# Moving the lower split of W2, the order of two ScalarE steps and a queue of row loads in a graph transformer kernel

### What does this kernel compute?

```python
def _linear_attn(x, Wq, Wk, Wv, Wo, bo):
    q = softmax(split(x @ Wq) * scale, axis=-1)
    k = softmax(split(x @ Wk) * scale, axis=-2)
    v = split(x @ Wv)
    context = einsum('bhnd,bhne->bhde', k, v)
    out = einsum('bhnd,bhde->bhne', q, context)
    return merge(out) @ Wo + bo

def _forward(x, ...):
    for i in range(4):
        h = _layernorm(x, ln1_g[i], ln1_b[i])
        x = x + _linear_attn(h, Wq[i], Wk[i], Wv[i], Wo[i], bo[i])
        h = _layernorm(x, ln2_g[i], ln2_b[i])
        x = x + (gelu(h @ W1[i] + b1[i]) @ W2[i] + b2[i])
    return x

# then, for each token, the two experts with the largest gates:
#   x = x + g1 * expert_1(xn) + g2 * expert_2(xn)
xn = _layernorm(x)
x = x + gnn(xn, edge_index) + mix(xn) ; ...
```

### What was edited?

Three things are changed.

- In each mixer layer VectorE makes the lower part of W2 (two halves) after it has made the lower part of `mo`, ahead of the first addition of the mix product; before, one half stood ahead of the step `cx` and the other behind it.
- ScalarE applies the normalisation to both parts of group 0 (`h_apply` 0 and 1) before it copies the first transposed pair (`h_upper` 0); before, the order was apply 0, copy 0, apply 1, copy 1. TensorE has eight filler matmuls behind the first transpose instead of four.
- In the return stage both loads of a tile are issued by SyncE on its queue, one behind the other, and count on one semaphore; before, the second one was issued by GpSimd on its queue with a semaphore of its own.

```diff
--- before.py
+++ after.py
@@ -560,7 +560,7 @@
     def chunk_landed(k):
 
         b = k % (UB * UG)
-        return s[f"rw{b}"], (8 * NUN + 16 * len(range(b, NT, 4)) if b < 4 else past.get(f"rw{b}", 0)) + 16 * (k // (UB * UG) + 1)
+        return s[f"rw{b}"], (16 * (NUN // 2) if b < 4 else past.get(f"rw{b}", 0)) + 16 * (k // (UB * UG) + 1)
 
     def chunk_used(k):
 
@@ -633,7 +633,6 @@
                             ("cg_ld0", "w1_ld", 48 + 4 * NCG), ("cg_ld1", "w2_ld", 64 + 4 * NCG), ("cg_ld2", "msg_ld1", 4 * NCG), ("cg_ld3", "xin_ld", 32),
                             ("rw5", "gat0", 16 * GC * NCG + 16 * NUN), ("rw6", "gat1", 16 * GC * NCG + 16 * NUN), ("ch_used", "bc_ps", NL * NG),
                             ("yo_st0", "rw0", 0), ("yo_st1", "rw1", 0), ("yo_st2", "rw2", 0), ("yo_st3", "rw3", 0),
-                            ("cg2_ld0", "rw0", 8 * NUN), ("cg2_ld1", "rw1", 8 * NUN), ("cg2_ld2", "rw2", 8 * NUN), ("cg2_ld3", "rw3", 8 * NUN),
                             ("cg_used", "d_add", GT * NL * NG), ("tr_hi", "q_hi", 3 * NG * NL)):
         s[new], past[new] = s[old], value
 
@@ -950,7 +949,8 @@
 
             if t >= 4:
                 sp.wait_ge(s["cg_used"], past["cg_used"] + t - 3)
-            sp.dma_start(cg_rows(t, 0)[0:TP], ytok[t * TP:(t + 1) * TP, :]).then_inc(s[f"cg_ld{t % 4}"], 16)
+            for k in range(2):
+                sp.dma_start(cg_rows(t, k)[0:TP], ytok[k * N + t * TP:k * N + (t + 1) * TP, :]).then_inc(s[f"cg_ld{t % 4}"], 16)
 
         for i in range(4):
             sp.wait_ge(s[f"yo_st{i}"], past[f"yo_st{i}"] + 16 * (NUN // 2))
@@ -1177,10 +1177,6 @@
             scatter(u)
         for i in range(4):
             pool.wait_ge(s[f"yo_st{i}"], past[f"yo_st{i}"] + 16 * (NUN // 2))
-        for t in range(NT):
-            if t >= 4:
-                pool.wait_ge(s["cg_used"], past["cg_used"] + t - 3)
-            pool.dma_start(cg_rows(t, 1)[0:TP], ytok[N + t * TP:N + (t + 1) * TP, :]).then_inc(s[f"cg2_ld{t % 4}"], 16)
         with pool.If(rest_flag(pool) == 1):
             for j in range(GT):
                 pool.wait_ge(s[f"t1_st{j}"], 32 * NG)
@@ -1610,7 +1606,7 @@
             keep_warm(12)
             for p in range(2):
                 turn_h(l, 0, p)
-                keep_warm((4, 3)[p])
+                keep_warm((8, 3)[p])
             mix_up(l, 0, 0)
             mix_up(l, 0, 1)
             for g in range(NG):
@@ -2265,8 +2261,9 @@
             w2_upper(l)
             act.wait_ge(s["mo_ps"], l + 1)
             nc.scalar.activation(mo[0][:, :, :], b_bank.rearrange("p (h d) -> p h d", h=H), ACT.Copy).then_inc(s["mo_hi"], 1)
+            for part in range(2):
+                h_apply(l, 0, part)
             for p in range(2):
-                h_apply(l, 0, p)
                 h_upper(l, 0, p)
             mix_hidden(l, 0, 0)
             for g in range(NG):
@@ -2897,11 +2894,9 @@
                 me(nc.vector.tensor_scalar(ta[:, f, :], t_bank[:, f * D:(f + 1) * D], lng[:, l, 0, f:f + 1], lnb[:, l, 0, f:f + 1], ALU.mult, ALU.add))
             me.join(dve)
             dve.nop().then_inc(s["ta_go"], 1)
-            w2_lower(l, 0)
             dve.wait_ge(s["cx_ps"], l + 1)
             nc.vector.tensor_tensor(cx[:, :, :], a_bank[:, 0:H * P].rearrange("p (h c) -> p h c", h=H),
                                     blocks[:, :].unsqueeze(1).to_broadcast([P, H, P]), ALU.mult).then_inc(s["cx_go"], 1)
-            w2_lower(l, 1)
             dve.wait_ge(s["mo_hi"], l + 1)
             nc.vector.tensor_tensor(mo[1][:, :, :], b_bank.rearrange("p (h d) -> p h d", h=H), mo[0][:, :, :], ALU.subtract).then_inc(s["mo_lo"], 1)
 
@@ -2928,11 +2923,12 @@
                 dve.wait_ge(s["w1_hi"], 2 * l + h + 1)
                 nc.vector.scalar_tensor_tensor(w1[1][:, h, :], w1r[:, h, :], lng[:, l, 1, h:h + 1], w1[0][:, h, :], ALU.mult, ALU.subtract).then_inc(s["w1_lo"], 1)
 
-        def w2_lower(l, h):
-
-            dve.wait_ge(s["w2_hi"], 2 * l + h + 1)
-            half = slice(4 * h, 4 * h + 4)
-            nc.vector.tensor_tensor(w2[1][:, half, :], w2r[:, half, :], w2[0][:, 4 * h:4 * h + 4, :], ALU.subtract).then_inc(s["w2_lo"], 1)
+        def w2_lower(l):
+
+            for h in range(2):
+                dve.wait_ge(s["w2_hi"], 2 * l + h + 1)
+                half = slice(4 * h, 4 * h + 4)
+                nc.vector.tensor_tensor(w2[1][:, half, :], w2r[:, half, :], w2[0][:, 4 * h:4 * h + 4, :], ALU.subtract).then_inc(s["w2_lo"], 1)
 
         def up_bias(l):
 
@@ -3129,6 +3125,7 @@
             for h in range(H):
                 keep_context(l, NG - 1, h)
             mix_matrix(l)
+            w2_lower(l)
             mix_add(l, 0, 0)
             mix_add(l, 0, 1)
             h_stats(l, 0, 0)
@@ -3530,9 +3527,8 @@
             before = (g - 1) * GT
             for j in range(GT):
                 t = g * GT + j
-                dve.wait_ge(s[f"cg_ld{t % 4}"], past[f"cg_ld{t % 4}"] + 16 * (t // 4 + 1))
+                dve.wait_ge(s[f"cg_ld{t % 4}"], past[f"cg_ld{t % 4}"] + 32 * (t // 4 + 1))
                 me.link(dve, nc.vector.scalar_tensor_tensor(zt(t), cg_rows(t, 0)[0:TP], m12[:, 0, t:t + 1], zt(t), ALU.mult, ALU.add))
-                dve.wait_ge(s[f"cg2_ld{t % 4}"], past[f"cg2_ld{t % 4}"] + 16 * (t // 4 + 1))
                 nc.vector.scalar_tensor_tensor(zt(t), cg_rows(t, 1)[0:TP], m12[:, 1, t:t + 1], zt(t), ALU.mult, ALU.add).then_inc(s["cg_used"], 1)
                 if g and j == 0:
                     row_scales(g - 1)
```

### What does the profiler show before the change?

One profiled execution on the slowest core, in us unless ns is written; L12 is line 12 of the kernel. 1 busy time (PEld: TensorE's weight loads), 2 busy tenths in 40 slices (PEclk: granted clock), 3 DMA queues, 4 the chain that ended last, 5 costly groups with the idle time before them and its releaser, 6 DMA issues. The chain is left out here.

```text
span 2742.0 us, 47381 instructions
## 1 busy us (share of the span) xinstructions
PE 2375.8 (87%) x16074; PEld 2217.7 (81%) x16074; DVE 1833.8 (67%) x4657; ACT 1399.5 (51%) x3080; POOL 1285.5 (47%) x1446
## 2 busy tenths in 40 slices
PE   7788999899989998996997699767787888888898
PEld 6668998899889988896777699756676788888798
DVE  5666877777767776665776565486766666665665
ACT  4335665455545664554653444442243555554787
POOL 1203553354425552565875356416665566665100
PEclk9999999999999999998995699978897999999899
DMA  5201112111211111224324445456663366665011
GB/s 112 62 17 47 45 45 66 42 44 43 74 32 47 45 52 40 57 59 109 93 71 125 133 141 162 110 174 183 168 176 111 108 173 194 177 188 174 24 36 31
DMA packets 150534, 259.77 MB, mean 95 GB/s; under 512 B 39687, under 2 KB 94896, under 8 KB 150169
## 3 DMA queue, kind: packets, MB, share of 16 engines
q0 software_dynamic: 51504, 150.65, 20.1%
q1 hardware_dynamic: 98792, 106.09, 13.2%
HBM read 219.82 MB, written 36.83 MB: 94 GB/s over the span
## 5 line engine op out<-in xcount | busy, mean ns | idle before, releaser
L1035 POOL DMA_INDIRECT gat<-table,srcT x400 | 415.2, 1038 | 341.9 <-DVE m L2960 200.2
L1203 POOL DMA_INDIRECT x_rows<-table,srcT x392 | 401.3, 1024 | 252.5 <-issue 91.8
L669 PE MATMUL pa<-w,act 128*125 128x256 f32 x2400 | 359.7, 288 | 17.7 <-DVE act L2717 15.8
L669 PE MATMUL pb<-hT,w 128*128 128x378 f32 (+1 forms) x1920 | 336.1, 311 | 6.7 <-ACT gf L2096 5.0
L669 PEld LDWEIGHTS pa<-w,act 128*125 128x125 f32 x2400 | 314.6, 187 | 22.6 <-DVE act L2717 20.0
L669 PEld LDWEIGHTS pb<-hT,w 128*128 128x128 f32 x1920 | 286.2, 189 | 10.1 <-issue 5.0
L2096 ACT ACTIVATE gf<-pb,b1s 128x378 f32<-128x378 f32 (+1 forms) x320 | 165.6, 518 | 129.3 <-PE pb L669 89.7
L2717 DVE TENSOR_TENSOR act<-gf,act 128x378 fp32r<-128x378 f32 (+1 forms) x320 | 153.8, 483 | 102.1 <-ACT act L2099 61.9
L2405 ACT ACTIVATE gf<-pb,bne 128x378 f32<-128x378 f32 (+1 forms) x214 | 129.7, 606 | 127.3 <-remote 44.6
L669 PE MATMUL pa<-fw,actb 128*125 128x256 f32 x1200 | 173.9, 287 | 14.1 <-DVE actb L3737 9.2
L669 PEld LDWEIGHTS pa<-fw,actb 128*125 128x125 f32 x1200 | 158.9, 191 | 16.5 <-DVE actb L3737 11.0
(11 more groups left out here) (553 smaller groups left out, 5969.4 us busy)
## 6 DMA issues: line engine op xcount, KB each, us to landing
e<-in_L_ffn_W_dram SPq DMA_DIRECT2D x40, 512.0 KB, 5.0
spill<-m SPq DMA_DIRECT2D x80, 170.0 KB
msg<-spill SPq DMA_DIRECT2D x40, 340.0 KB
fraw<-in_L_ffn_W_dram SPq DMA_DIRECT2D x32, 256.0 KB
w1r<-in_L_mix_W_dram SPq DMA_DIRECT2D x7, 1024.0 KB, 4.9
gat<-table,srcT POOLq DMA_INDIRECT x400
x_rows<-table,srcT POOLq DMA_INDIRECT x392
table<-trow SPq DMA_DIRECT2D x25, 224.0 KB
```

The source lines that it names most:

```text
L669: mm = nc.tensor.matmul(ps, lhs(l), rhs(r), start=first and n == 0, stop=last and n == 2)
L1035: pool.indirect_dma_start(out=gat[:, i % 2, c, :], out_offset=None, in_=table0, in_offset=bass.IndirectOffsetOnAxis(ap=srcT[:, i * GC + c: ...
L1203: pool.indirect_dma_start(out=x_rows[:, n % UB, c, :].bitcast(F32), out_offset=None, in_=table1, in_offset=bass.IndirectOffsetOnAxis(ap=sr ...
```

### What were the times without the change?

| what | value |
|---|---|
| median of 3 runs | 2743.76 us |
| lowest, highest | 2736.82, 2747.11 us |
| the profiled execution, its own time | 2743.76 us |
| its span | 2742.0 us |
| TensorE matmul busy | 2375.8 us (87%) |
| VectorE busy | 1833.8 us (67%) |
| ScalarE busy | 1399.5 us (51%) |
| GpSimd busy | 1285.5 us (47%) |
| granted TensorE clock, mean | 0.937 |
| chain that ended last: TensorE, VectorE, ScalarE | 31%, 6%, 2% of the span |

### What was expected?

The prediction put both places on the path: the four layer heads, where TensorE waits on VectorE and ScalarE, and the return stage's start, where VectorE waits for rows. 2743.8 + 7.3 - 2.2 = 2748.9 us, given as 2749, range 2739 to 2760.

### What happened to the run time?

The kernel now needs 0.52% more time.

| | before | changed |
|---|---|---|
| median | 2744.38 us | 2759.44 us |
| lowest to highest, 11 runs each | 2733.42 to 2752.17 | 2749.79 to 2767.75 |
| ratio, 95% interval | | 1.0052 [1.0033, 1.0070] |
| profiled execution | 2743.76 us | 2747.2 us |
| GpSimd busy | 1285.5 us | 1268.6 us |

The changed kernel is about 0.5% slower, some 14 us. The two profiled executions differ by only 3.4 us, so their ends can't be subtracted: the last stretch, which the change doesn't touch, happened to take 893.5 us (1848.5 to 2742.0) in the one and 884.3 us (1861.1 to 2745.4) in the other. Stretches that begin and end at the same instructions can be compared.

What follows compares the result with a forecast made beforehand.

Steps and rivals of the forecast that it cites:

- The step on the loads: Start of the return stage: both loads back to back on SyncE's queue remove most of VectorE's second wait, about 2.2 us gained.
- The rival named in the prediction: Return stage: load pairs late in each of five tile groups, 12.5 us more, 2763.6 us; chance of any slower end 0.13.
- The step on the layer heads: Head of each of four mix layers: 0.65 + 1.17 = 1.82 us later per layer, 7.3 us for four.
- The two halves of W2's lower part: Layer head: 2.44 us of work in a 1.79 us free stretch on VectorE puts the first addition 0.65 us later.
- ScalarE's copy of the first transposed pair: Layer head: first `hT` copy, behind the second normalisation, begins 1.17 us later, and the steps following it move with it.
- Taking the W2 halves away from their old place: Layer head: gains next to nothing, as they ran in VectorE time that was waiting for other engines anyway.
- The eight fillers: Layer head, TensorE: the four more filler matmuls fit into the longer gap; no time was added for them.
- the likeliest case: Whole kernel: time within half a per cent of before, chance 0.82.

### Why the sum missed the cost of the loads

**The main cause.** Of the about 14 us (2744.38 to 2759.44 us, ratio 1.0052 [1.0033, 1.0070]) the return stage makes 8.8 us: it takes 82.8 us instead of 74.0. Both loads of a tile (125 rows of 1 KB each) now come over SyncE's queue, at 119 GB/s with a DMA share of 0.34, so the pair of 250 KB that a tile needs arrives every 2.17 us, and VectorE waits 14.8 us in 17 places where it waited 5.4 us in two. Before, one load of each pair ran on that queue and the other on GpSimd's, the two together moved 161 GB/s at a share of 0.54, and VectorE waited for no pair after the first. The other 5.4 us are in the four layer heads, judged below. With the loads alone moved, the stage took 82.8 us and the kernel 1.0037 [1.0015, 1.0059] of before; with every load cut into 112 and 13 rows on the same queue the rate was 153 GB/s, the stage 73.8 us and the kernel, with the rest of the change in it, at 1.0017 [0.9995, 1.0039].

What limits such a load is how its 125 rows are cut over the DMA engines. In a stretch where the queue never ran empty, a share of 0.34 is about that of five of the sixteen engines (5/16 is 0.31), and the packets say the same: five small packets go with each load of 125 rows, and 29 with the same rows cut into 112 and 13. That each small packet ends one engine's part of a load, and that both loads of a pair sat on the same five engines, is inferred: the trace doesn't name the engines, but the share did not double when the queue held both. The Trainium skill has the rule for this in DMA: Bandwidth & Descriptors, section "Why a DMA increments its semaphore by 16 and not by 1": a DMA from SyncE or ScalarE is cut over the largest number of engines up to 16 that divides the slowest dimension of both its sides, and takes the lowest-numbered ones. That gives 5 for 125 rows, 16 for 112 and 13 for 13, and the small packets (5, and 29 for the cut pair) and the shares of 0.34 and 0.55 agree with it. The same page, in "Rules for kernel authors", holds that spreading DMAs over several issuing engines brings no bandwidth. For these loads the measurement decides otherwise, 161 GB/s with both queues against 119 GB/s with one. But no run here shows that a second queue adds bandwidth of itself: GpSimd's queue cut the same 125 rows in another way (packets of some 4 KB, not 1 KB), and one queue alone moved 153 GB/s once the load was cut.

**The step on the loads: wrong in sign.** The prediction read the second of two waits at the start of the stage (2.96 us, then 2.49 us for the partner on GpSimd's queue) and booked 2.2 us of it as gain from putting the loads back to back, with a ring of four slots to hide the rest. (Where the other 0.3 us of the 2.49 stay, it didn't say.) That second wait did go, but the first grew from 2.96 to 4.02 us, and 16 of the 24 tiles behind it were waited for too, 0.7 us each on the mean. The step failed because it asked when the first load lands and not at what rate one queue delivers. A ring of four slots doesn't hide a rate of 2.17 us a pair from a consumer that takes 1.37 us a tile in a burst of five. The consumer's rate stood in the trace of before, where the additions of one tile follow those of the last by 1.37 us (1782.16 to 1783.53 us); the queue's rate was never asked for. One load takes half of 2.17 us there, 1.08 us, so one a tile stays under 1.37 us and two do not. The average over the stage would not have warned either: before, VectorE took 2.2 us a tile, other work included, about what the one queue delivers. Little of a wait inside a burst was given back by the pause behind it: the waits for rows grew by 9.4 us, the stage by 8.8. The term was booked as -2.2 us and measured +8.8 us.

**The rival named in the prediction** was that the pairs come late again and again: 12.5 us more for the stage, 2763.6 us in all. It came true in kind, with 8.8 us for the stage and 2759.44 us in all, but not for its reason: it blamed the table stores in the same queue and one wait for each five tiles. The waits were there from the second tile on, at 1784.73 us, while SyncE issued the first table store at 1801.20 us, behind the loads of the twelfth tile; and with the loads cut by rows the stage took 73.8 us with the stores still in that queue.

**The step on the layer heads: right in mechanism, a third too large.** The prediction had 1.82 us a layer, 7.3 us for four; the traces show 1.36 us a layer, 5.4 us, the same in every layer. With the changed heads and the return stage as before the kernel took 1.0019 [0.9992, 1.0045] of before: where 5.4 us would put it, though the interval holds 1.0 as well.
- The two halves of W2's lower part, now behind the subtraction that makes the lower part of `mo`: 0.65 us forecast, 0.28 us measured to the start of the first normalisation, and 0.30 us by the kernel that leaves them at their old place (14.34 instead of 14.64 us). This is the term that was too large. Back to back the two took 2.35 us instead of 2 x 1.22, and they started at 1058.14 us, 0.09 us before the subtraction's nominal end (1057.54 + 0.69), so the first addition to `z` came 0.39 us later behind the start of the subtraction, not 0.65. The second addition followed the first by 0.60 us (1060.41 to 1061.01) instead of 0.70 (1060.22 to 1060.92), as TensorE had its product ready, and gave another 0.1 us back.
- ScalarE's copy of the first transposed pair (`hT`) behind the second normalisation: 1.17 us forecast, 1.08 us measured, and 1.06 us with that order and the fillers alone. The copy had to wait for a GpSimd result it didn't need; everything to the first up product followed it one by one, as forecast.
- Taking the W2 halves away from their old place gained nothing, as forecast: the wait for ScalarE's `mo` took it up (VectorE idle 1.89 us instead of 0.76 us).
- The eight fillers fitted in the gap: TensorE's last one ended at 1068.10 us, and it then stood idle for 0.76 us until VectorE had freed the bank for the next transpose. No cost of theirs shows.

**The total.** 2748.9 us forecast, 2759.44 us measured; inside the range of 2739 to 2760 us by half a microsecond. That is luck: the loads' term was 11.0 us off and of the wrong sign, the heads' term 1.9 us too large, and the two errors in part cancel. The direction was right only because the heads' 7.3 us outweighed the 2.2 us of gain. The size was a third of what was measured, and the likeliest case, within half a per cent, is at the edge: 1.0052 lies just outside it and its interval reaches to both sides. The heads' 5.4 us and the stage's 8.8 us add to 14.2 us, 0.52%, which accounts for the measured ratio of 1.0052 [1.0033, 1.0070].

### What carries over to other kernels?

Before moving transfers onto one queue, compare rates and not first landings: the microseconds that one tile's bytes need on that queue against the microseconds the consumer takes for a tile in its fastest burst, not on the average of the stage. Read the DMA share beside the GB/s: here a share of 0.34 under a full queue was the sign that the shape of the transfer was the limit and not the traffic, and a cut at 112 rows, a multiple of sixteen, brought the stage back from 82.8 to 73.8 us. In a serial chain between engines, look at what the step put first waits for: here ScalarE's copy, ready to go, stood 1.06 us behind a normalisation that had to wait for GpSimd.

### What did the runs show of the hardware?

- A load of 125 rows of 1 KB on SyncE's queue: 1.08 us each when streamed, 119 GB/s at a DMA share of 0.34. The same bytes as 112 and 13 rows: 153 GB/s at 0.55, with VectorE, busy for 8.77 of these 10 us, setting part of the pace. The first comes with five packets under 512 B, the second with 29.
- The same traffic over two queues, SyncE's and GpSimd's: 161 GB/s at 0.54, with GpSimd's loads in packets of some 4 KB and SyncE's of some 1 KB.
- With late rows, and so later work for TensorE, its granted clock in the long stretch of the return stage was 0.64 on the mean instead of 0.78 (the levels are 1.2 and 2.4 GHz, 0.50 and 1.00), and 228 matmuls took 50.1 instead of 43.3 us; with the loads alone moved it was 0.67 and 48.4 us, and with the rows in time again 0.78 and 43.8 us.
- Two subtractions of 128x1024 (the W2 halves) back to back on VectorE took 2.35 us, against 1.22 us for one standing alone.
